# Mixture-of-experts loops: second layer first on TensorE, scatter ahead of the gather on GpSimd

### Which function is being tuned?

```python
router_probs = softmax(x @ router_w.T + router_b + 0.1 * expert_weights)
top_p, top_i = top_k(router_probs, 2); top_p = top_p / top_p.sum()
h = gelu(einsum('bsd,edh->bseh', x, w1) + b1)
expert_out = einsum('bseh,ehd->bsed', h, w2) + b2
y = (top_p[..., None] * take_along_axis(expert_out, top_i[..., None], 2)).sum(2)
```

### What does the change do?

In the loop of TensorE down_proj of tile n is put ahead of up_proj of tile n+2 and turn_x of tile n+4; in the loop of GpSimd the scatter of tile n, with its wait for y, is put ahead of the gather of tile n+6, with its wait for the gate. ScalarE and VectorE keep their order.

```diff
                 for n in range(N):
+                    pool.wait_ge(y_ready, n + 1)
+                    scatter(n, n)
                     if n + AHEAD < N:
                         wait(pool, gate_kept, n + AHEAD - RX + 1)
                         gather(n + AHEAD, n + AHEAD)
-                    pool.wait_ge(y_ready, n + 1)
-                    scatter(n, n)
...
                 def body(i, turn=RX):
                     for u in range(turn):
                         n = RX * i + u
-                        e = expert_of(n)
+                        down_proj(n, u, expert_of(n))
                         if exists(n + 2):
                             up_proj(n + 2, u + 2)
                         if exists(n + 4):
                             turn_x(n + 4, u + 4, i + 1)
-                        down_proj(n, u, e)
```

### What did one profiled run look like?

One profiled execution on the slowest core, in us unless ns is written; L12 is line 12 of the kernel. 1 busy time (PEld: TensorE's weight loads), 2 busy tenths in 40 slices (PEclk: granted clock), 3 DMA queues, 4 the chain that ended last, 5 costly groups with the idle time before them and its releaser, 6 DMA issues. The chain is left out here.

```text
span 1636.2 us, 28939 instructions
## 1 busy us (share of the span) xinstructions
PE 1169.2 (71%) x8627; PEld 902.2 (55%) x8627; DVE 858.3 (52%) x2357; ACT 595.2 (36%) x1144; POOL 809.9 (49%) x913
## 2 busy tenths in 40 slices
PE   3448844892776777726776889896999784787773
PEld 2437742781565676615443555553888544676762
DVE  4551136467844444478784553336899526343444
ACT  2124325341344444424321223224445541444441
POOL 6226656464245565542534767863444101566553
PEclk9659987996789899968987999997999995989897
DMA  3041126000511111120304444531000013111115
GB/s 110 2 167 43 47 79 112 1 0 3 173 31 38 42 41 42 41 106 11 97 1 105 98 79 104 115 53 52 1 0 0 8 47 134 40 42 43 39 43 173
DMA packets 87405, 96.49 MB, mean 59 GB/s; under 512 B 19509, under 2 KB 66742, under 8 KB 86774
## 3 DMA queue, kind: packets, MB, share of 16 engines
q1 hardware_dynamic: 63542, 53.61, 11.2%
q0 software_dynamic: 22848, 32.85, 9.1%
q10 hardware_dynamic: 896, 8.55, 1.3%
HBM read 65.71 MB, written 29.26 MB: 58 GB/s over the span
## 5 line engine op out<-in xcount | busy, mean ns | idle before, releaser
L1105 PE MATMUL psum<-f_xsT,f_w1e 128*128 128x128 f32 x1448 | 227.3, 306 | 93.8 <-ACT f_w1e L1140 66.0
L1073 POOL DMA_INDIRECT d_y<-f_y,f_dst x181 | 178.3, 985 | 185.3 <-DVE f_y L1217 148.7
L1105 PEld LDWEIGHTS psum<-f_xsT,f_w1e 128*128 128x128 f32 x1448 | 200.2, 214 | 114.5 <-ACT f_w1e L1140 73.2
L1069 POOL DMA_INDIRECT f_xs<-d_xn,f_src x181 | 175.3, 969 | 140.4 <-POOLq L851 86.2
L1113 PE MATMUL psum<-f_w,f_hT 128*128 x1448 | 213.5, 294 | 4.4 <-ACT f_hT L1155 3.0
L1113 PEld LDWEIGHTS psum<-f_w,f_hT 128*128 128x128 f32 x1448 | 190.2, 205 | 10.9 <-issue 6.2
L1186 DVE TENSOR_TENSOR f_hpre<-psum,f_b 128x512 f32<-128x512 f32 x142 | 98.1, 691 | 181.9 <-issue 68.3
L560 PE MATMUL psum<-ident,xn 128*128 128x128 f32 x256 | 48.3, 366 | 142.9 <-DVE xn L533 142.7
L1155 ACT ACTIVATE f_hT<-f_hpre 128x512 f32<-128x512 f32 x142 | 89.4, 630 | 135.6 <-DVE f_hpre L1186 97.5
L1140 ACT COPY f_w1e<-f_w 128x512 f32 x181 | 111.8, 618 | 54.8 <-PEq L851 48.6
L2422 POOL DMA_INDIRECT d_acc<-f_y,f_token x64 | 100.9, 1576 | 47.8 <-DVE f_y L2750 30.2
(11 more groups left out here) (464 smaller groups left out, 2407.6 us busy)
## 6 DMA issues: line engine op xcount, KB each, us to landing
f_w<-d_y SPq DMA_DIRECT2D x20, 512.0 KB, 7.6
d_xn<-xn ACTq DMA_DIRECT2D x3, 2080.0 KB, 11.7
f_w<-in_L_ffn_W SPq DMA_DIRECT2D x2, 2048.0 KB, 8.7
a_v<-in_ctx SPq DMA_DIRECT2D x4, 1024.0 KB, 7.9
f_wg<-in_WgT SPq DMA_DIRECT2D x16, 256.0 KB
f_wu<-in_WuT SPq DMA_DIRECT2D x16, 256.0 KB
f_wd<-in_WdT SPq DMA_DIRECT2D x16, 256.0 KB
f_xs<-d_xn,f_src POOLq DMA_INDIRECT x181
```

The source lines that it names most:

```text
L1069: nc.gpsimd.indirect_dma_start(xs[:, u % RX, :], None, k.d_xn, bass.IndirectOffsetOnAxis(m.src[:, n:n + 1], 0)).then_inc(gathered[u % RX], 16)
L1073: nc.gpsimd.indirect_dma_start(k.d_y, bass.IndirectOffsetOnAxis(m.dst[:, n:n + 1], 0), y[:, u % RT, :], None).then_inc(scattered[u % RT], 16)
L1105: last = nc.tensor.matmul(BH[u % 2][:, s * P:(s + 1) * P], w1e[:, u % RT, s * P:(s + 1) * P], xsT[:, u % RT, :], start=True, stop=True)
```

### How long did it take before?

| | before |
|---|---|
| median of three runs | 1637.09 us (1629.89 to 1640.44) |
| profiled execution, own time | 1637.9 us |
| its span | 1636.2 us |
| granted TensorE clock, mean | 0.87 |
| PE busy | 1169.2 us, 71% |
| VectorE busy | 858.3 us, 52% |
| GpSimd busy | 809.9 us, 49% |
| ScalarE busy | 595.2 us, 36% |

### Faster or slower?

| | before | changed |
|---|---|---|
| median of the runs taken together | 1634.8 us | 1656.07 us |
| lowest to highest | 1629.89 to 1640.44 | 1647.79 to 1658.38 |
| profiled execution, its span | 1636.2 us | 1646.1 us |
| TensorE busy | 1169.2 us | 1162.2 us |
| start of the first transposition to start of the last second-layer matmul, loop without biases | 114.7 us | 116.2 us |

The account below looks back on a forecast made before the run. The prediction took the expert loops to be bound by a ring through all engines, with gathers landing just in time. It summed 1637 + 38 (late y) - 20 (filled weight waits) = 1655 us, range 1610 to 1695 us.

Parts of the forecast that it names:

- Several engines in a ring set the pace, with gathers just in time: Expert loops: no engine is full, a ring through all binds them; 28 of 67 transposes wait for a gather.
- The moves on TensorE and GpSimd cancel but for VectorE, which stays: Expert loops: the two moves cancel on paper; VectorE still adds the first bias of tile n+2 before y of n.
- y, and scatter and gather behind it, come 1.9 us later: Stages with biases: y waits for four first-layer matmuls and the bias, 1.9 us; scatter and gather come that much later.
- The delay costs 38 us, by way of the gathers: Two stages with biases: 1.9 us once in three tiles, for the 28/67 of transposes without slack, costs 38 us.
- A second layer that runs during the wait for copied weights gains 20 us: TensorE: a ready second layer runs in 15 waits ahead of a first layer; at most 35 us, 20 taken.
- The loop without biases counts as nothing: Stage without biases: y has no such delay there, so its change in time is counted as nothing.
- The other side: the gathers keep enough slack, all waits are filled, 1602 us: Expert loops: gathers keep slack at three tiles' distance, weight waits fill fully, 1602 us; faster by over 1% had chance 0.26.

### Why the time was forecast rightly and its parts were not

The main cause of the measured 1.2% is that TensorE was given a new order and VectorE was not. VectorE makes the first bias of tile n+2 before y of tile n; TensorE now makes the second layer of tile n before the first layer of tile n+2. VectorE therefore waits, with the second layer done, for a first layer that comes after it: 88.2 us in the stretch of 470 to 690 us, against 8.3 before (all its idle time ahead of the bias rose less, from 88.9 to 131.0 us). With VectorE making y first as well, the changed kernel took 1639.28 us, 1.0012 of before (0.9978 to 1.0046), where the change took 1.0118. It is the mismatch that costs and not either order: with GpSimd's order as before, the new order of TensorE alone cost 1.0% (1.0102), y first on VectorE alone cost 1.4% (1.0138), and both together took 0.9992 of before.

The forecast was 1655 us, as 1637 plus 38 lost less 20 gained; 1656.07 us was measured. Point by point:

- **Several engines in a ring set the pace, with gathers just in time.** Partly shown. With the scatter put ahead of the gather on GpSimd alone, and TensorE as it was, the kernel took 1659.99 us (1.013) and TensorE's matmuls waited 145.4 us for gathers, where they had waited 48.1. The gathers do set the pace where they are made later.
- **The moves on TensorE and GpSimd cancel but for VectorE, which stays.** VectorE was the right engine to look at. But one price was put at nothing: the new order of TensorE leaves one first and one second layer fewer between a tile's first layer and its second, so bias and activation have a tile's time less to be ready.
- **y, and scatter and gather behind it, come 1.9 us later.** This step failed in its size: it took y of before to be prompt. From the signal of a second layer to the first operation on its y the trace has 1.2 us before and 2.2 us after the change; from the modelled end it is 2.3 and 2.6 us. So the delay grew by 0.3 to 1.0 us.
- **The delay costs 38 us, by way of the gathers.** This step failed in its path. TensorE's matmuls did wait longer for gathers, 91.9 us where it had been 48.1. But with the gather put ahead of the scatter again, and TensorE's new order kept, these waits fell to 25.0 us and the kernel still took 1652.16 us, 1.0102 of before (1.0058 to 1.0145) against the change's 1.0118: no difference that these runs can tell. TensorE waited ahead of the second layer for the activation instead (111.5 us). Behind the gather stood a second wait worth as much, through bias and activation. What y first on VectorE takes away measures about 17 us, not 38: the ratio went from 1.0118 to 1.0012, 1.06% of 1637 us, with some 9 us of doubt either way by the two intervals; in the profiled executions the loops with biases gave back 6.9 of the 13.0 us by which they had grown.
- **A second layer that runs during the wait for copied weights gains 20 us.** No such gain showed. The wait did vanish (93.8 us to 0.0), yet with TensorE's new order and y first on VectorE, and with GpSimd's order either way, the kernel is at 1.0012 and 0.9992 of before. ScalarE copies the weights for tile n+2 right behind the activation of tile n, which waits for VectorE's bias (49.8 us in that stretch of the kernel before). The second layer of tile n needs that same activation, so it is ready only one copy, 0.62 us, sooner than the copied weights are. Put first, it waits in the copy's place: 49.0 and 65.6 us for the activation in these two kernels in 470 to 690 us, where the first layer had waited 27.5 us for the copy. A wait that ends on a late engine is filled by little of the work that needs the same engine. Whether the bias, which stands behind y in these kernels, used up a small gain can't be told from them.
- **The loop without biases counts as nothing.** It grew by 1.5 us in the profiled executions, 114.7 to 116.2.
- **The other side: the gathers keep enough slack, all waits are filled, 1602 us.** No kernel here came near it; the lowest ratio is 0.9992.

So the forecast number was luck: a cost taken too high by some 21 us was offset by a gain of 20 that did not show.

The forecast did not see TensorE's load of the expert's number coming to stand bare ahead of the second layer. The profile after puts 39.2 us to it, and it reads like a cause. With that load made a tile earlier the kernel took 1657.18 us, no less, since TensorE was then idle 114.1 us ahead of the transposition, where it had been 92.7, and waited 36.7 us for the activation, where it had been 24.1. The Trainium skill (DMA: Bandwidth & Descriptors, Latency and other measured facts) gives a `tensor_load` a floor of about 600 ns. The trace after has less for the instruction itself, 0.295 to 0.497 us on TensorE with a median of 0.303, and the measurement decides; with the register operations behind it, TensorE stood idle 0.37 and 0.64 us ahead of two second layers.

Open: ScalarE and VectorE at times stand still together and go on within 0.1 us of each other, in part with no releaser that the profile names. The longest such stretch of 470 to 690 us was 4.3 us before and 3.1 us with the change; with the scatter put ahead of the gather alone it was 1.8 us, and with y first alone in the old kernel there was none over 1 us. What the trace does show is that they wait for TensorE's signals: before, 78 of the 138 recorded signals of a second layer came over 0.5 us after its modelled end (one with its end at 592.97 came at 596.38), after the change 15 of 118. Why they come late was not tried. As the kernels differ in it, some of their differences may lie there.

### What carries over to other kernels?

Where engines run one software pipeline in program order, the order of the stages is a property of all of them: when a stage is moved on one engine, look at each engine that feeds or drains it, or results can wait there behind work that isn't ready. Before pricing a delay, read from the trace how late the result already was. And bringing the engines into step need not be a gain: here it only took the loss away. Before counting on a wait being filled, follow it to the engine that is late, and ask whether the work put there hangs on that same engine. When undoing one part makes one wait vanish and the time stays, look at where TensorE waits now: here gathers and activations were two routes of one delay, and only the runs that changed VectorE's order as well moved the time.

### What did the runs show of the hardware?

TensorE can slow down after a wait, which makes such a wait dearer than its length. In the changed kernel with GpSimd's old order, timeline and then stretches (busy time with counts for PE, PEld, DVE, ACT, POOL, then granted clock, DMA share, GB/s):

```profile
561.98 0.27 PE L1098 MATMUL psum<-ident,f_xs 128*128 128x128 f32 x1
563.60 0.27 ACT L1144 COPY f_xsT<-psum 128x128 f32<-128x128 f32 x1 [3.04 <-PE psum L1098]
563.68 0.69 DVE L1185 TENSOR_TENSOR f_hpre<-psum,f_b 128x512 f32<-128x512 f32 x1 [3.83 <-PE psum L1105]
...
565.27 1.15 PE L1113 MATMUL psum<-f_w,f_hT 128*128 x8 [3.02 <-ACT f_hT L1154]
...
566.26 1.72 PE L1105 MATMUL psum<-f_xsT,f_w1e 128*128 128x128 f32 x8
...
568.39 1.85 PE L1113 MATMUL psum<-f_w,f_hT 128*128 x8 [0.21 <-ACT f_hT L1154]
```

```profile
563.50:566.00 2.50, 0.73 (x6) 0.74 (x7) 1.30 (x4) 1.68 (x4) 0.70 (x1) 1.00 0.01 2
566.00:570.00 4.00, 3.79 (x21) 3.40 (x21) 2.59 (x8) 1.95 (x4) 2.53 (x4) 0.57 0.11 34
570.00:574.00 4.00, 3.24 (x30) 3.01 (x28) 1.32 (x5) 1.82 (x5) 2.94 (x4) 1.00 0.19 58
```

TensorE stood idle 3.02 us by the modelled ends, and at least 1.7 us by its signal of the first layer, which came at 563.55. The second layer then still ran at the full 2.4 GHz (1.15 us). Over 566 to 570 us the granted clock is 0.57, most of that time at the lower level of 1.2 GHz, and the four matmuls of a layer take 1.72 and 1.85 us where they take 1.06 to 1.15 at 2.4 GHz. The Trainium skill (TensorE: Matmul & The Clock Gate, Part 1: The HAM clock gate) says that the slow state is the default and activity releases it; this stretch agrees, with 1.00 again from 570 us on, behind 4 us in which TensorE was busy 3.79. It doesn't follow every wait: in the kernel before, six of the eight idle times of over 2 us in 470 to 690 us had no slow matmul soon behind them.

The end of a matmul is modelled, and what waits for it can go on later. Here the transposition ends at 562.25 and ScalarE is released at 563.60, 1.35 us later; the first layer ends at 562.15 and VectorE is released at 563.68, 1.53 us later. The signal of that first layer is in the trace at 563.55.

A pair of kernels with quite different waits can take the same time: idle time ahead of the second layer was 4.4 us before and 160.9 us with the new order of TensorE and y first on VectorE, GpSimd as before, at 0.9992 of the time.
